# Eight attention and MLP layers in one kernel: 64-wide head pairs taken two at a time, with the PSUM banks laid out anew

## The diff under test

The 64-wide attentions go by double steps. In a double step TensorE does the scores of two pairs, then the weighing of two pairs (those four pairs back), then the projections, transposes and output products of two pairs each. `psT` and `psM` become the two halves of one tile `psTM`; it also takes the scores of pairs 2 and 3, before the first weighing and the first output product. Two pairs share a score tile from pair 2 on, side by side (`score_at`), and the transposes of all pairs go into `psS`. From pair 2 on, VectorE takes the maxima of two pairs in one instruction; rounding and remainder of two weighed pairs are one instruction each, except for the last two pairs. `QK` holds four pairs in place of three. The value projections of a self attention move to the ends of the first four double steps. The MLPs and the masked attention keep their order. The diff, cut (of the second and later parts mostly the added lines are shown):

```diff
@@ -112,7 +112,8 @@
 
 DOWN_LAG = 3
 
-AHEAD = 2
+DOUBLES = PAIRS // 2 + 2
+VALUES_AT = [(0, 0), (1, 0), (0, 1), (1, 1)]
...
@@ -333,8 +329,9 @@
 
         psS = [ctx.enter_context(nc.psum_tensor(f"psS{i}", [P, 2, 512], F32)) for i in range(2)]
 
-        psT = ctx.enter_context(nc.psum_tensor("psT", [P, 512], F32))
-        psM = ctx.enter_context(nc.psum_tensor("psM", [P, B, D], F32))
+        psTM = ctx.enter_context(nc.psum_tensor("psTM", [P, 2, 512], F32))
+        psT = psTM[:, 0, :]
+        psM = psTM[:, 1, :].rearrange("p (b n) -> p b n", b=B)
 
         x_loaded, context_loaded = sem("x_loaded"), sem("context_loaded")
         norms_loaded, hidden_bias_loaded, rows_loaded = sem("norms_loaded"), sem("hidden_bias_loaded"), sem("rows_loaded")
...
@@ -373,26 +370,35 @@
         def rounded(i):
             return hi_done, i + 1
 
+        score_tiles = [psS[0], psS[1], psTM, psTM, psS[1], psS[1], psS[0], psS[0]]
+        score_at = [0, 0, 0, GT, 0, GT, 0, GT]
         def head_scores_of(ph, s, h):
 
             if KIND[ph] == L1:
                 return psS[s % 2][:, 0, h * P:(h + 1) * P]
-            return psS[s % 2][:, h // 2, (h % 2) * P:(h % 2 + 1) * P]
+            at = score_at[s] + (h % 2) * P
+            return score_tiles[s][:, h // 2, at:at + P]
+        def negmax_of(ph, s, h):
+            if KIND[ph] == L1:
+                return negmax[:, s % RING * 4 + h:s % RING * 4 + h + 1]
+            at = s // 2 % 2 * 8 + h // 2 * 4 + s % 2 * 2 + h % 2
+            return negmax[:, at:at + 1]
 
         def turned_bank(ph, s):
 
-            if KIND[ph] != L1 and s + LAG >= PAIRS:
-                return psS[(s + LAG) % 2][:, 0, :]
-            return psT[:, :]
+            if KIND[ph] == L1:
+                return psT[:, :]
+            return psS[1 if s in (4, 5) else 0][:, s % 2, :]
 
         def weighed_bank(ph, s):
 
 
             if KIND[ph] == L1:
                 return psS[s % 2][:, 1, :]
-            if s + LAG < PAIRS:
-                return psS[(s + LAG + 1) % 2][:, 1, GT:2 * GT]
-            return psS[(s + LAG) % 2][:, 1, 0:GT] if s < PAIRS - 1 else psT[:, 0:GT]
+            return psS[1][:, 0, 0:GT] if s == PAIRS - 1 else psT[:, s % 2 * GT:(s % 2 + 1) * GT]
 
         def product_bank(m):
...
+                    if d == 4:
+                        pool.wait_ge(p_ready, quad(ph, PAIRS - 1) + 1)
+                    low_parts(base + 2 * d - 1)
+                    if d < DOUBLES:
+                        low_parts(base + 2 * d)
+                    if d == 2:
+                        add_bias(ph)
+                if kind in (SELF, CROSS):
+                    attention(ph)
+                    continue
...
@@ -587,27 +614,31 @@
+                for d in range(DOUBLES):
+                    if 2 <= d <= 4:
+                        round_two(ph, 2 * d - 4)
+                    if d == 4:
+                        drain_early(ph, 0)
+                        drain_early(ph, 1)
+                    if d == 5:
+                        round_o(ph, PAIRS - 2)
+                        round_o(ph, PAIRS - 1)
+                    if ph == 0 and d == 2:
+                    if d < 4:
+                        exps(ph, 2 * d)
+                        exps(ph, 2 * d + 1)
+                    if d == 4 and KIND[ph + 1] == FF:
+                    if KIND[ph] == SELF and d < 4:
+                        drain_v(ph, *VALUES_AT[d], USE_AT[("V", ph, *VALUES_AT[d])])
+                    if d == DOUBLES - 1:
+                    round_units(base + 1 + 2 * d)
+                    round_units(base + 2 + 2 * d)
...
@@ -738,15 +769,26 @@
+                    to = negmax[:, s % RING * 4:(s % RING + 1) * 4].rearrange("p (e b) -> p e b", e=2)
+                else:
+                    heads = score_tiles[s][:, :, 0:GT].rearrange("p e (b n) -> p e b n", b=B)
+                    to = negmax[:, 0:8].rearrange("p (e q b) -> p e q b", e=2, q=2)[:, :, s, :]
+                dve.reduce_max(to, heads, AX_X, negate=True).then_inc(max_ready, 1)
+            def maxima_of_two(ph, s):
+                dve.wait_ge(s_full, quad(ph, s + 1) + 1)
+                heads = score_tiles[s][:, :, :].rearrange("p e (h n) -> p e h n", n=P)
+                at = s // 2 % 2 * 8
+                dve.reduce_max(negmax[:, at:at + 8].rearrange("p (e h) -> p e h", e=2), heads, AX_X,
+                               negate=True).then_inc(max_ready, 2)
...
@@ -815,30 +863,52 @@
+                drain_pair(ph, 0)
+                drain_pair(ph, 1)
+                maxima(ph, 0)
+                maxima(ph, 1)
+                drain_pair(ph, 2)
+                drain_pair(ph, 3)
+                reciprocals(ph, 0)
+                low_parts(STEP_BASE[ph])
+                low_parts(STEP_BASE[ph] + 1)
+                maxima_of_two(ph, 2)
+                reciprocals(ph, 1)
+                drain_pair(ph, 4)
+                drain_pair(ph, 5)
+                reciprocals(ph, 2)
+                drain_turned(ph, 0)
+                drain_turned(ph, 1)
+                low_parts(STEP_BASE[ph] + 2)
+                low_parts(STEP_BASE[ph] + 3)
+                maxima_of_two(ph, 4)
+                reciprocals(ph, 3)
+                if ph == 0:
+                    split_context()
+                drain_pair(ph, 6)
+                low_two(ph, 0)
+                drain_pair(ph, 7)
+                reciprocals(ph, 4)
+                drain_turned(ph, 2)
+                drain_turned(ph, 3)
+                reciprocals(ph, 5)
+                maxima_of_two(ph, 6)
+                low_two(ph, 2)
+                drain_turned(ph, 4)
+                reciprocals(ph, 6)
+                drain_turned(ph, 5)
+                reciprocals(ph, 7)
+                normalise(ph, 7)
+                low_two(ph, 4)
+                drain_turned(ph, 6)
+                drain_turned(ph, 7)
+                low_o(ph, 6)
+                low_o(ph, 7)
...
@@ -1033,33 +1103,35 @@
                     pe.wait_ge(pt_ready, quad(ph, 0))
 
             def scores(ph, s):
-                scores_free(ph, s)
-                if s > LAG:
-
-                    pe.wait_ge(o_lo, o_use(ph, s - LAG - 1) + 1)
+                if s == 0 and quad(ph, 0):
+                    pe.wait_ge(exp_done, quad(ph, 0))
+                    pe.wait_ge(pt_ready, quad(ph, 0))
+                if s == 4:
+                    pe.wait_ge(exp_done, quad(ph, 1) + 1)
+                if s == 6:
+                    pe.wait_ge(pt_ready, quad(ph, 3) + 1)
                 pe.wait_ge(*drained(USE_AT[("QK", ph, s)]))
                 for b in range(B):
                     for e in range(2):
                         part = slice(e * HD, (e + 1) * HD)
                         tok = slice(b * P, (b + 1) * P)
                         if KIND[ph] == SELF:
-                            keys = QK[part, s % (AHEAD + 1), GT + b * P:GT + (b + 1) * P]
+                            keys = QK[part, s % 4, GT + b * P:GT + (b + 1) * P]
                         else:
                             keys = KC[part, s, tok]
-                        ins = pe.matmul(psS[s % 2][:, e, tok], QK[part, s % (AHEAD + 1), tok], keys, start=True, stop=True)
+                        at = score_at[s] + b * P
+                        ins = pe.matmul(score_tiles[s][:, e, at:at + P], QK[part, s % 4, tok], keys, start=True, stop=True)
                 ins.then_inc(s_full, 1)
 
             def turn(ph, s):
-                pe.wait_ge(p_ready, quad(ph, s) + 1)
+                pe.wait_ge(p_ready, quad(ph, s + 1 if KIND[ph] != L1 and s in (4, 6) else s) + 1)
                 if KIND[ph] == L1:
 
                     if s:
                         pe.wait_ge(pt_ready, quad(ph, s))
                     else:
                         pe.wait_ge(o_lo, o_use(ph, 0))
-                elif s + LAG >= PAIRS:
-
-                    pe.wait_ge(exp_done, quad(ph, min(s + 1, PAIRS - 1)) + 1)
                 ps = turned_bank(ph, s)
                 for h in range(4):
                     ins = pe.transpose(ps[:, h * P:(h + 1) * P], Pr[:, s % RING, h * P:(h + 1) * P], ident[:, :])
@@ -1067,9 +1139,9 @@
 
             def weigh(ph, s):
                 pe.wait_ge(pt_ready, quad(ph, s) + 1)
-                if s + LAG < PAIRS:
-
-                    pe.wait_ge(exp_done, quad(ph, s + LAG - 1) + 1)
+                if s == 0:
+                    pe.wait_ge(exp_done, quad(ph, 3) + 1)
                 ps = weighed_bank(ph, s)
                 for b in range(B):
                     for e in range(2):
...
@@ -1108,40 +1180,37 @@
+                pair(ph, 0)
+                pair(ph, 1)
+                for d in range(DOUBLES):
+                    if d < 4:
+                        scores(ph, 2 * d)
+                        scores(ph, 2 * d + 1)
+                    if d >= 2:
+                        if d == 2:
+                        if d == 4 and KIND[ph] == SELF:
+                        weigh(ph, 2 * d - 4)
+                        weigh(ph, 2 * d - 3)
```

(113 more changed lines are left out.)

2 lines of the change are left out of this document (removed).

## The computation

```python
h = layernorm(x, ln1_g, ln1_b)
q = (h @ Wq).reshape(b, n, HEADS, D_HEAD)      # HEADS 16, D_HEAD 64
k = (ctx @ Wk).reshape(b, m, HEADS, D_HEAD)    # ctx is h in self attention
v = (ctx @ Wv).reshape(b, m, HEADS, D_HEAD)
sim = jnp.einsum('bihd,bjhd->bhij', q, k) * SCALE
attn = jax.nn.softmax(sim, axis=-1)
out = jnp.einsum('bhij,bjhd->bihd', attn, v).reshape(b, n, HEADS * D_HEAD)
x = out @ Wo + bo + x
```

## The kernel as it stood

| what | before |
|---|---|
| time, median of 3 runs (lowest to highest) | 325.07 us (323.66 to 325.65) |
| the profiled execution's own time, and its span on the slowest core | 324.28 us, 322.5 us |
| TensorE matmuls busy | 305.2 us, 95% of the span, 2464 matmuls |
| VectorE busy | 186.2 us, 58%, 500 instructions |
| ScalarE busy | 200.2 us, 62%, 572 instructions |
| GpSimd busy | 203.5 us, 63%, 118 instructions |
| chain of waits that ended last, by engine | TensorE 66%, GpSimd 14%, VectorE 11%, DMA 3%, issue 3%, ScalarE 2% |
| TensorE idle before transposes, waiting for GpSimd's normalisation | 2.6 us |
| TensorE idle before weighing, waiting for VectorE's copy | 1.5 us |

### Profiler output for the unedited kernel

How to read it: one execution, slowest core, us unless ns; L and a number is a source line. 1 busy time by engine, 2 the same in 40 slices (tenths; PEclk the granted TensorE clock), 3 DMA queues, 4 the chain that set the end, 5 groups by cost and what they waited for, 6 DMA issues and landing times.

```text
span 322.5 us, 6526 instructions; the slowest of 8 cores (316.3 to 322.5 us)
## 1 busy us (share of the span) xinstructions
PE 305.2 (95%) x2464; PEld 270.9 (84%) x2464; DVE 186.2 (58%) x500; ACT 200.2 (62%) x572; POOL 203.5 (63%) x118
## 2 busy tenths in 40 slices
PE   6999699999999999999999899999999989999896
PEld 6887598977889998899999778788878867878895
DVE  4665255477656444156446977675465576766543
ACT  1685567458875984865563569744966746883231
POOL 0469585706985599598884059893599571887000
PEclk9799879999999999999999999999999999999999
DMA  6996954840347186657446021454444260000001
GB/s 128 288 278 158 257 169 67 172 89 2 97 140 219 32 197 202 209 121 219 143 130 196 1 66 45 145 152 123 127 130 132 67 196 2 1 2 0 2 0 35
DMA packets 27631, 38.21 MB, mean 118 GB/s; under 512 B 2512, under 2 KB 16720, under 8 KB 27472
## 3 DMA queue, kind: packets, MB, share of 16 engines
q1 hardware_dynamic: 27456, 37.77, 43.4%
q10 hardware_dynamic: 144, 0.02, 0.0%
HBM read 37.52 MB, written 0.26 MB: 117 GB/s over the span
## 4 chain that ended last, share of the span: by engine, by line
PE 66%; POOL 14%; DVE 11%; DMA 3%; issue 3%; ACT 2%; SPq 0%; DVEq 0%; ACTq 0%
PE psG L922 11%; PE psG L924 9%; PE psG L923 9%; POOL WL L473 7%; PE psM L922 5%; POOL Pr L480 5%; PE psS L1077 4%; PE psM L924 4%; PE psM L923 4%; PE psS L1049 4%; DMA raw<-in_L_xattn_a_Wk 3%; PE psT L1065 2%; PE psS L1181 2%; DVE PT L765 2%; PE psS L1065 2%
## 5 line engine op out<-in xcount | busy, mean ns | idle before, releaser
L473 POOL TENSOR_TENSOR WL<-raw,WH 128x1024 fp32r<-128x1024 f32 (+1 forms) x66 | 155.4, 2372 | 56.4 <-ACT WH L517 46.9
L517 ACT ACTIVATE WH<-raw 128x1024 fp32r<-128x1024 f32 x68 | 71.6, 1062 | 16.3 <-DMA raw<-in_L_xattn_a_Wk 9.8
L542 ACT ACTIVATE Pr<-psS,negmax 128x128 f32<-128x128 f32 x176 | 62.0, 370 | 10.6 <-DVE negmax L748 10.3
L480 POOL TENSOR_TENSOR Pr<-Pr,rsum 128x512 f32<-128x512 f32 x39 | 40.4, 1040 | 35.5 <-DVE rsum L753 35.5
L922 PE MATMUL psG<-hTh,WH 128*128 128x256 f32 x192 | 58.6, 305 | 0.1
L923 PE MATMUL psG<-hTl,WH 128*128 128x256 f32 x192 | 54.7, 285 | 0.0
L924 PE MATMUL psG<-hTh,WL 128*128 128x256 f32 x192 | 54.7, 285 | 0.0
L922 PE MATMUL psM<-WH,OH 128*128 128x256 f32 x144 | 44.4, 308 | 0.1
L769 DVE TENSOR_SCALAR QK<-psG 128x512 f32<-128x512 f32 (+1 forms) x48 | 26.7, 557 | 26.2 <-PE psG L924 24.0
L922 PEld LDWEIGHTS psG<-hTh,WH 128*128 128x128 f32 x192 | 37.0, 193 | 4.7 <-issue 2.4
L923 PE MATMUL psM<-WL,OH 128*128 128x256 f32 x144 | 40.6, 282 | 0.0
(11 more groups left out here) (104 smaller groups left out, 590.6 us busy)
## 6 DMA issues: line engine op xcount, KB each, us to landing
raw<-in_L_xattn_Wq SPq DMA_DIRECT2D x10, 512.0 KB, 4.7
raw<-in_L_xattn_Wo SPq DMA_DIRECT2D x10, 512.0 KB, 4.4
raw<-in_L_xattn_a_Wq SPq DMA_DIRECT2D x4, 512.0 KB, 10.0
raw<-in_L_xattn_a_Wo SPq DMA_DIRECT2D x4, 512.0 KB, 8.0
raw<-in_L_xattn_Wk SPq DMA_DIRECT2D x8, 256.0 KB, 3.8
raw<-in_L_xattn_Wk SPq DMA_DIRECT2D x16, 128.0 KB, 4.6
raw<-in_L_xattn_ff_Wp SPq DMA_DIRECT2D x8, 256.0 KB, 3.9
raw<-in_L_xattn_Wv SPq DMA_DIRECT2D x8, 256.0 KB, 3.4
```

The source lines that it names most:

```text
L473: pool.tensor_tensor(WL[:, i % SLOTS, part], raw[:, i % RAWS, part], WH[:, i % SLOTS, part].bitcast(F32), ALU.subtract).then_inc(lo_done[" ...
L480: pool.tensor_tensor(p4, p4, rsum[:, s % RING, :].unsqueeze(2).to_broadcast([P, 4, P]), ALU.mult).then_inc(p_ready, 1)
L517: act.activation(WH[:, i % SLOTS, :], raw[:, i % RAWS, :], ACT.Copy).then_inc(hi_done, 1)
L542: ins = act.activation(Pr[:, s % RING, h * P:(h + 1) * P], head_scores_of(ph, s, h), ACT.Exp, bias=negmax[:, s % RING, h:h + 1], accum_out ...
```

## Forecast, written ahead of the run

TensorE was taken to set the pace inside the attention stages. From 325 us, 11 us saved on changes of array shape and 6 us of new waiting gave 320 us, range 314 to 327 us.

## On the chip

Change in run time: +1.7%.

| what | before | after |
|---|---|---|
| time, median of 4 runs on one chip (lowest to highest) | 324.88 us (323.66 to 325.65) | 330.52 us (328.82 to 331.36) |
| ratio of the times, 95% interval | | 1.0166 (1.0103 to 1.0228) |
| span of the slowest core in the profiled execution | 322.5 us | 328.4 us |
| mean granted TensorE clock, median core of each die | 0.994 and 0.997 | 0.982 and 0.989 |
| TensorE matmuls busy, 2464 of them in both | 305.2 us | 294.8 us |

A forecast was written before the change was run, and what follows sets the result against it.

The forecast's parts named there:

- gain per change of array shape: TensorE in the five 64-wide attentions: thirteen fewer shape changes per stage at 0.17 us each, saving 11 us.
- 6 us of net new waiting: TensorE in the five 64-wide attentions: the coarser step adds an estimated 1 to 1.5 us per stage, 6 us in all.
- one split of 2.37 us that "can" precede: End of a 64-wide attention: a 2.37 us GpSimd weight split can precede the last pairs' 1.04 us normalisation.
- strongest way to the other side: Double steps wait for eight exponentials and normalisations behind a split: 15 us lost, 329 us; slower by over 1% given 0.13.
- That the cross attentions would wait most: The three cross attentions: most of the net new waiting, as they have fewest products to cover it; 6 us over all stages.

## Looking back

### Why the prediction was wrong

- **The prediction was 320 us (314 to 327), with a 0.62 chance of faster by over 1%. The kernel took 330.5 us, 1.7% more than before, outside the range.**
- **The gain per change of array shape was right.** It was taken as 0.17 us, thirteen fewer in each of five attentions, 11 us. Adding sixteen such changes to each attention, against a control with the same matmuls added where no shape changes, cost 2.6 to 2.7 us, so 0.16 to 0.17 us each. The Trainium skill, page "TensorEngine Tiling (Array Packing)", section "Key Properties", says that changing the tiling mode drains TensorE; the runs agree in that each change costs time, the price just given, and do not show a drain as such.
- **The step that failed is the estimate of 6 us of net new waiting**, 1 to 1.5 us a stage. With 11 us gained and 5.6 us lost on balance, it was 16 to 17 us. On core 0 the second and third cross attentions lost 4.9 us each (2.7 us longer in spite of 2.2 us saved, which is thirteen changes at 0.17 us), the first cross attention 1.0 us and the second self attention 1.5 us, the first MLP 2.3 us, and the first stage (the first self attention), 58.4 us in the mean of the cores in both kernels, gave back all of its 2.2 us: about 17 us. Of these, 6.7 us (1.0, 1.5 and 2.1 us twice) stayed in four attentions when the order of the weight preparation was mended. That is the waiting which the prediction had in mind, and its 6 us for it was about right. The other 10 us, for blocks of weight preparation and for the clock behind them, it had no term for.
- **The main cause: weight preparation stood in blocks in front of work on the path.** Every engine runs a fixed program, and the splits and roundings of weight units moved with the pairs. At the end of the second and third cross attentions GpSimd did two splits in a row, 4.7 us, between the normalisations of pairs 5 and 6, where the kernel before had one (2.4 us). TensorE was idle 2.9 us for it, and behind that its granted clock fell to 0.57 over 3 us, at 1.3 us more (38.2 against 36.9 us). Moving these splits behind the normalisations, and nothing else, took both stages from 38.2 to 35.4 us, 1.5 us of it for the stall and 1.3 us for the clock.
- **The prediction had named this wait, but as one split of 2.37 us that "can" precede, and gave it no term of its own in the sum.** Its strongest way to the other side, 329 us by eight exponentials and normalisations behind a split, was near the outcome, but in part by luck: it charged 3 us or more to each of five attentions, where two lost 4.9 us, two 1.0 and 1.5 us, and an MLP 2.3 us. Only its part with the split held. With the splits moved the transposes began as soon as the last pair was normalised and TensorE no longer waited there, so ScalarE's exponentials were not what held the stage's end. What was missed in the sum is the count: two splits in a piece, because a double step carries two steps' worth of weights.
- **Two places were not looked at, because the prediction read the attentions alone.** In the last double step ScalarE rounded a weight unit after the end of the stage, where in the kernel before it did so ahead of it. The MLP behind the first cross attention, untouched by the diff, became 2.3 us longer. With that rounding put back the MLP took 25.2 us again, as before. In the first stage ScalarE waited 4.6 us for the DMA of the next attention's weights ahead of rounding the context, TensorE 5.3 us for the bank that the context stood in, and the granted clock fell to 0.51 behind. With all three orders mended (the splits behind the normalisations, the rounding ahead of the stage's end, and in the first stage the next attention's weight unit behind the context) the kernel took 316.4 us, 0.982 of the kernel before (0.975 to 0.989); without the last of them it was level, 1.0005. The last is not a gain of the double steps alone: in the kernel before, too, ScalarE stood 6.5 us in front of the same weights on one core, TensorE was idle 2.5 us for it, and the granted clock then fell to 0.5. The kernel before was not run with that order mended.
- **The granted clock was not in the sum at all.** It turned a stall of about 3 us into one of over 4 us in two stages, which is 2.6 us of the outcome on core 0, and it also ran low in the first. There the slowest core of the kernel before had a mean of 0.917, and core 0 of the changed one 0.945.
- **That the cross attentions would wait most held for two of the three.** Mended, the second and third still take 35.4 us against 35.5 us: TensorE waits 2.2 us more for normalisations and remainders than before, which is all that the fewer changes of shape give. The first cross attention lost 1.0 us, less than the 1.5 us of the second self attention. The gain of the mended kernel lies elsewhere: 1.3 us in the first cross attention, 0.7 us in the second self attention, and 3.9 us in the first stage (54.5 against 58.4 us in the mean of the cores). Of these 3.9 us some 1.7 us are there when only cores whose clock stayed at 1.00 in that stage are compared (54.4 against 56.1 us); the rest goes with the clock, which was lowered on five cores before and on one now. How much of the 1.7 us comes from the changes of shape was not taken apart.

### What to carry to other kernels

When work is regrouped into larger steps, list for every engine what else hangs on the step counter, here weight rounding, weight splits and the waits for their DMA, and check what comes to stand in front of a result that the bottleneck engine waits for; in one stage two background jobs of 2.4 us in one piece cost 2.8 us (1.5 us where the clock stayed up), and thirteen fewer changes of array shape saved 2.2 us. Put such jobs behind the critical instruction of the step, and those that wait for a DMA behind everything that does not need it. Cut both traces at the stage ends and compare stage by stage: a stage whose code did not change but whose length did points at the queue of work handed over to it.

### What the runs showed of the hardware that was not expected

- A change of array shape (full, 64 rows, 64 columns) costs TensorE 0.16 to 0.17 us each, measured on whole stages (2.6 to 2.7 us for sixteen) against a control with the same matmuls, and not only on two neighbouring rows.
- The clock after a stall differs between cores with the same program: behind the same idle stretch of 2.9 us at the end of the second cross attention the cores 0 to 3 and 7 fell to a lower clock and took 38.2 to 38.4 us for that attention, the cores 4 to 6 kept 1.00 and took 36.9 us.
- After a wait of 5.3 us in the first stage the granted clock of core 0 read 0.51 and 0.50 in two windows of 3 us, though TensorE was busy throughout the second (windows of the changed kernel: length, then busy time and count of TensorE's matmuls, its weight loads, VectorE, ScalarE and GpSimd, then granted clock, DMA share, GB/s):

```profile
33.00:36.00 3.00, 0.00 (x0) 0.00 (x0) 0.00 (x0) 1.64 (x3) 1.87 (x2) 1.00 1.05 258
36.00:39.00 3.00, 1.39 (x6) 1.39 (x7) 2.23 (x4) 3.00 (x17) 3.00 (x2) 0.51 1.06 266
39.00:42.00 3.00, 3.00 (x17) 3.00 (x15) 1.35 (x4) 0.41 (x3) 0.64 (x2) 0.50 1.01 312
```
